# First loads on two queues, a bank for each of the first stages, and the second batch's Q behind the first scores

## The chip, the cores and the metric

The kernel runs on one core of one Trainium2 chip. The metric is the device time of one execution in microseconds. TensorE (PE in the rows) multiplies and transposes, VectorE (DVE) reduces, ScalarE (ACT) exponentiates and copies, GpSimd (POOL) does elementwise work, and SyncE (SP) issues most DMAs. The engines work through their own instruction lists in order and wait for each other by semaphores.

## The reference

A cross-attention block and a mixture-of-experts block on x of 4 x 512 rows of 256:

```python
kp = k @ Wk.T + bk                       # k = v = ctx_1024
qp = q @ Wq.T + bq                       # q = layernorm(x)
att = softmax(einsum('bhqd,bhkd->bhqk', qh, kh) / sqrt(16))     # 16 heads of 16
x = x + (einsum('bhqk,bhkd->bhqd', att, vh) reshaped) @ Wc.T + bc
n = layernorm(x)
s = softmax(n @ router_w.T + router_bias); top 4 of 32 experts, weights normalised
x = x + sum_j w_j * expert_j(n) + (silu(n @ sgate.T) * (n @ sup.T)) @ sdown.T
```

## The kernel before, in words

**Attention.** Each batch has 16 heads. Q and K are computed in fp32 and split into three bf16 parts. ACT adds the bias twice (lines 849 and 850), DVE (batch 0) or POOL (later batches) makes the second and third part (lines 414 to 416), SP stores the parts to DRAM (line 482) and copies them back as stacked operands: for batch 0 in halves of heads, six copies each (line 491), for later batches in twelve copies (line 504). A product over 96 such rows then has nearly fp32's accuracy.

**Units and slots.** A unit is one head and a quarter of the keys or queries: 16 units to a group of four heads, 256 in all. For each unit TensorE computes the scores twice. The first product (line 679, into `m_bank`) serves only the row maxima, which DVE reduces (line 1260). When the 16 maxima of a group are there, DVE splits and turns them round (line 1132), and SP copies them in four small DMAs (line 512) into three extra rows of the operand. The second product (line 667, into `s_bank`) then yields scores already less their maximum; ACT exponentiates them (line 881), and a third product (line 693) multiplies by the values. In slot s TensorE issues the scores of unit s and the maxima of unit s + 25, and every fourth slot the products with the values. Score unit 16 needs the maxima's rows of group 1.

**What sets the order.** The order of every engine is written out by hand: all of them run the same loop over slots, and `stage_plan` puts the other stages into slots. A stage is K(b, c) or Q(b, c), a half of a projection, four pieces on TensorE (line 608); NT(b, c), the transposes of half of the normalised x (line 614); and the stages behind attention. Each engine does its share of a stage at its slot or the next. Before slot -25 nothing but stages runs. All stages use one PSUM bank, `misc`, one after the other: TensorE waits for `misc_free` before each. The maxima use three banks, the scores three, `o_bank` one.

**SP's list.** SP first issues the loads: wk, context of batch 0 transposed (`ctxT`) and plain (`ctxn`), x of batch 0, the biases, wq, small ones, then x of batches 1 to 3 and the rest. In slot order it then stores the parts of each K and Q, issues the next context's load behind K(b, 1), the stack copies, the rows of maxima of group g in slot 16 g - 7, and for batch 1 the stack copies every second slot from slot 8 on.

**The opening.** x(0) has to be landed, its statistics taken (line 1151), normalised (line 1138) and transposed before Q(0, 0). The product for the maxima of unit 0 waits for both first halves, K(0, 0) and Q(0, 0), stacked.

## Time and profile before

| | us |
|---|---|
| median of 3 runs | 591.74 (586.51 to 595.52) |
| the profiled execution | 591.25 |
| its span, first to last instruction | 589.5 |
| mean granted TensorE clock | 0.962 |
| busy: PE, DVE, ACT, POOL | 518.2, 385.9, 311.5, 288.2 |
| slot 0's score product starts | 61.84 |
| slot 16's score product starts | 75.76 |

The span is shown by engine: a row of the timeline gives start and duration, and in square brackets how long the engine had been idle before it and who ended the wait. Rows with "SPq" are DMA issues; their duration is that of issuing, and the landing is later. A granted clock of 1.00 is 2.4 GHz, one of 0.50 is 1.2 GHz. Several pieces are merged into one row with "x4".

### The profile page before, as it was taken

Reading aid. Unit: us, or ns where it says so; the run is one execution under the profiler, and the core shown is the slowest. Engines: PE = TensorE matmul, PEld = TensorE weight load, DVE = VectorE, ACT = ScalarE, POOL = GpSimd, SP = SyncE. Lnnn points to the kernel's source line nnn. Section 1 sums busy time; section 2 is a strip of 40 time slices with the busy share of each in tenths; the row PEclk is TensorE's granted clock in tenths of the full one; section 3 lists DMA queues with packets and bytes.
Section 4 is the critical chain, followed back from the end, with each engine's and each line's share of the span. In section 5 each row is a group of like instructions: output and inputs, shape, how many; then the busy total and the mean of one; then the engine's idle time right before and its main releaser. Section 6 shows DMA issues by size and latency. Waiting matters only on the chain. (4 is left out here: it accounts for less than half of the span.)

```text
span 589.5 us, 11274 instructions
## 1 busy us (share of the span) xinstructions
PE 518.2 (88%) x2811; PEld 300.5 (51%) x2812; DVE 385.9 (65%) x1240; ACT 311.5 (53%) x641; POOL 288.2 (49%) x385
## 2 busy tenths in 40 slices
PE   2667899998999889989989898989999999999980
PEld 0222223333434233423423565549999999998650
DVE  2547697768978779789765138236666666665386
ACT  1222566575565555646677122127777777777100
POOL 4626441160813482604261057716777777777352
PEclk9968799998999899989999999989999999999996
DMA  8475262026400168101101994955555556554692
GB/s 235 158 226 168 89 154 55 29 90 171 107 2 29 54 199 244 58 1 58 38 31 56 425 412 160 302 183 148 173 173 173 168 169 182 169 174 140 251 412 78
DMA packets 60233, 90.58 MB, mean 154 GB/s; under 512 B 8390, under 2 KB 50982, under 8 KB 59686
## 3 DMA queue, kind: packets, MB, share of 16 engines
q1 hardware_dynamic: 50214, 66.69, 37.1%
q0 software_dynamic: 7680, 21.37, 10.1%
q10 hardware_dynamic: 2304, 2.10, 1.0%
q8 instruction: 16, 0.26, 0.2%
q14 instruction: 19, 0.16, 0.1%
HBM read 55.56 MB, written 34.28 MB: 152 GB/s over the span
## 5 line engine op out<-in xcount | busy, mean ns | idle before, releaser
L1260 DVE TENSOR_REDUCE mx<-m_bank 128x1 f32<-128x512 f32 x256 | 164.1, 681 | 55.1 <-PE m_bank L679 54.2
L881 ACT ACTIVATE weights<-s_bank 128x512 f32<-128x512 f32 x256 | 141.6, 603 | 89.2 <-PE s_bank L667 88.4
L679 PE MATMUL m_bank<-weights 96*128 96x512 bf16 x256 | 102.3, 406 | 19.3 <-DVE mx L1260 14.1
L1085 POOL DMA_INDIRECT choice_rows<-late,dest_k x96 | 94.4, 983 | 33.9 <-POOL dest_k L1077 23.4
L667 PE MATMUL s_bank<-weights 99*128 99x512 bf16 x256 | 98.8, 393 | 8.8 <-DMA weights<-mturn 7.7
L786 PE MATMUL m_bank<-late,early 128*128 128x128 f32 x768 | 103.0, 278 | 0.1
L786 PEld LDWEIGHTS m_bank<-late,early 128*128 128x128 f32 x768 | 94.8, 194 | 0.4 <-ACT early L912 0.3
L1046 POOL DMA_INDIRECT slot_rows<-xrow,slot_i x64 | 62.5, 977 | 44.6 <-DVEq L1251 25.0
L693 PE MATMUL o_bank<-weights 128*32 128x512 f32 x512 | 70.0, 619 | 0.0
L679 PEld LDWEIGHTS m_bank<-weights 96*128 96x128 bf16 x256 | 29.5, 115 | 67.9 <-DVE mx L1260 45.4
L667 PEld LDWEIGHTS s_bank<-weights 99*128 99x128 bf16 x256 | 26.0, 102 | 68.2 <-ACT weights L881 33.8
L1376 DVE TENSOR_TENSOR late<-m_bank,late 128x128 f32<-128x128 f32 x96 | 28.0, 292 | 49.2 <-ACT late L923 49.1
L912 ACT COPY early<-weights 128x512 f32 x96 | 58.3, 609 | 1.4 <-DVE early L1347 1.4
L414 POOL TENSOR_TENSOR early<-early 128x512 f32<-128x512 f32 x12 | 13.9, 1157 | 74.9 <-ACT early L850 74.9
L899 ACT ACTIVATE early<-s_bank 128x512 f32<-128x512 f32 x16 | 9.6, 597 | 74.0 <-PE m_bank L729 74.0
L1021 POOL TENSOR_SCALAR rstd<-mv 128x4 f32<-128x4 f32 x8 | 1.9, 234 | 94.1 <-DVE mv L1157 94.1
L608 PE MATMUL misc<-early,late 128*128 128x512 f32 x64 | 37.4, 714 | 10.1 <-DMA early<-in_ctxT 6.4
L1365 DVE COPY late<-s_bank 128x256 f32<-128x256 f32 x96 | 40.2, 418 | 0.3 <-PE s_bank L776 0.3
L1347 DVE TENSOR_TENSOR early<-m_bank,early 128x512 f32<-128x512 f32 x16 | 11.0, 690 | 43.6 <-ACT early L899 37.5
L776 PE MATMUL s_bank<-ident,late 128*128 128x128 f32 x192 | 37.0, 275 | 2.4 <-DMA late<-slot_rows 2.3
L776 PEld LDWEIGHTS s_bank<-ident,late 128*128 128x128 f32 x192 | 27.0, 142 | 12.8 <-DVE early L1347 3.1
L933 ACT ACTIVATE late<-s_bank,chosen 128x256 f32<-128x256 f32 x48 | 22.8, 474 | 16.6 <-DVE chosen L1379 11.6
(158 smaller groups left out, 761.0 us busy)
## 6 DMA issues: line engine op xcount, KB each, us to landing
late<-slot_rows SPq DMA_DIRECT2D x96, 134.0 KB
weights<-in_wall SPq DMA_DIRECT2D x4, 3072.0 KB, 20.2
weights<-parts SPq DMA_DIRECT2D x36, 256.0 KB, 4.9
weights<-choice_rows SPq DMA_DIRECT2D x16, 512.0 KB, 11.8
parts<-early SPq DMA_DIRECT2D x16, 384.0 KB, 2.6
slot_rows<-zeros SPq DMA_DIRECT2D x33, 134.0 KB, 3.0
weights<-parts SPq DMA_DIRECT2D x24, 128.0 KB, 2.6
early<-in_ctxT SPq DMA_DIRECT2D x4, 512.0 KB, 5.4
```

Source lines behind the costliest of these rows:

```text
L608: mm = pe.matmul(misc[:, :], w[:, i, c * P:(c + 1) * P], act[:, i, :], start=i == 0, stop=i == C - 1)
L667: pe.matmul(s_bank[s % S_BANKS][:, :], ks[b % 2][0:ROWS, h, t * P:(t + 1) * P], qs[b % 2][0:ROWS, h, :], start=True, stop=True).then_inc(s ...
L679: pe.matmul(m_bank[n % M_BANKS][:, :], qs[b % 2][0:SHIFT_ROW, h, t:T:QT], ks[b % 2][0:SHIFT_ROW, h, :], start=True, stop=True).then_inc(m_ ...
L693: mm = pe.matmul(o_bank[0][32 * j:32 * (j + 1), :], vaug[b % 2][:, t, h + j, :], expo[(first + j) % P_RING], start=t == 0, stop=t == QT - 1)
L776: mm = pe.transpose(s_bank[r % 2][:, i * P:(i + 1) * P], xg[:, r, i * P:(i + 1) * P], ident[:, :])
L786: mm = pe.matmul(m_bank[q][:, a * P:(a + 1) * P], gate_up[q][:, 2 * i + a, :], xT[q][:, i, :], start=i == 0, stop=i == C - 1)
L881: act.activation(expo[s % P_RING], s_bank[s % S_BANKS][:, :], ACT.Exp, scale=SCALE).then_inc(exp_done, 1)
L912: act.copy(gate_up[r % 2], weights[:, bass.ds(w, 2 * C * EH)].rearrange("p (c n) -> p c n", c=2 * C))\
L1046: pool.indirect_dma_start(slot_rows, bass.IndirectOffsetOnAxis(ap=slot_i[:, n:n + 1], axis=0), xrow[:, t, :], None).then_inc(scattered, 16)
L1085: pool.indirect_dma_start(choice_rows, bass.IndirectOffsetOnAxis(ap=dest_k[r][:, 0:1], axis=0), yo[:, r, :], None).then_inc(z_out[r], 16)
L1260: dve.tensor_reduce(mx[:, g % 2, t * GH + j:t * GH + j + 1], m_bank[n % M_BANKS][:, :], AX.X, ALU.max, negate=True).then_inc(m_done, 1)
L1365: dve.tensor_copy(xT[r % 2], s_bank[r % 2][:, 0:D].rearrange("p (c t) -> p c t", c=C)).then_inc(x_rdy, 1)
```

## The change

- The first loads are issued by two engines. ACT now issues x(0), the two biases, x(1) and bc; SP issues wk, ctxT, wq, ctxn and the rest. bc has a semaphore of its own, for which POOL's bias addition waits instead of the last of SP's loads.
- ACT loads its function table by an exponential of three elements ahead of everything.
- The first eight stages (now with NT(1, 0) and NT(1, 1)) go round over five banks (the three of the scores, `o_bank`, `misc`) and wait only for the stage five back. Slot 0's score waits for all eight.
- K(1, 0) goes from slot -20 to slot -22, K(1, 1) from -16 to -14, Q(1, 0) from -11 to 2, and Q(1, 1) from -4 to 7.
- Of the six stack copies of Q(0, 0) ACT issues three, behind its bias additions for K(0, 1).

```diff
--- before.py
+++ after.py
@@ -59,6 +59,8 @@
...
 LAG = 3
+OPENING, OPENING_BANKS = 8, 5
 S_BANKS, M_BANKS = 3, 3
@@ -87,10 +89,10 @@
...
-    for u, stage in enumerate((("K", 0, 0), ("NT", 0, 0), ("NT", 0, 1), ("Q", 0, 0), ("K", 0, 1), ("Q", 0, 1))):
-        put(-AHEAD - 6 + u, *stage)
-    for u, stage in ((-25, ("NT", 1, 0)), (-23, ("NT", 1, 1)), (-20, ("K", 1, 0)), (-16, ("K", 1, 1)),
-                     (-11, ("Q", 1, 0)), (-4, ("Q", 1, 1))):
+    for u, stage in enumerate((("K", 0, 0), ("NT", 0, 0), ("NT", 0, 1), ("Q", 0, 0), ("K", 0, 1), ("Q", 0, 1),
+                               ("NT", 1, 0), ("NT", 1, 1))):
+        put(-AHEAD - OPENING + u, *stage)
+    for u, stage in ((3 - AHEAD, ("K", 1, 0)), (11 - AHEAD, ("K", 1, 1)), (2, ("Q", 1, 0)), (7, ("Q", 1, 1))):
         put(u, *stage)
@@ -399,6 +403,13 @@
...
+        opening_ring = s_bank + [o_bank[0], misc]
+        def stage_bank(*stage):
+            no = STAGE_NO[stage]
+            return opening_ring[no % OPENING_BANKS] if no < OPENING else misc
         def projection_no(b, name, c):
@@ -415,6 +426,21 @@
...
+        def load_x(eng, b):
+            eng.dma_start(xres[:, b * QT:(b + 1) * QT, :],
+                          x[b * T:(b + 1) * T, :].rearrange("(k p) d -> p k d", p=P)).then_inc(ld_x[b], 16)
+        def stack_share(eng, b, name, c, blocks):
+            n = projection_no(b, name, c)
+            eng.wait_ge(parts_out[n % 2], 16 * (n // 2 + 1))
+            dst, which = (qs[b % 2], Q_PART) if name == "Q" else (ks[b % 2], K_PART)
+            for i in blocks:
+                eng.dma_start(dst[i:SHIFT_ROW:BLOCKS, c * H // C:(c + 1) * H // C, :],
+                              parts_d[b, int(name == "Q"), which[i], c * P:(c + 1) * P].rearrange("(h d) t -> d h t", d=HD))\
+                    .then_inc(opnd_first[c], 16)
         def load_numbers(eng, ap, top, why):
@@ -454,25 +480,16 @@
...
-            def load_x(b):
-                sp.dma_start(xres[:, b * QT:(b + 1) * QT, :],
-                             x[b * T:(b + 1) * T, :].rearrange("(k p) d -> p k d", p=P)).then_inc(ld_x[b], 16)
             sp.dma_start(wk[:, :, :], wkT.rearrange("(c p) n -> p c n", p=P)).then_inc(ld_wk, 16)
             load_ctx(0)
+            sp.dma_start(wq[:, :, :], wqT.rearrange("(c p) n -> p c n", p=P)).then_inc(ld_wq, 16)
             load_values(0)
-            load_x(0)
-            sp.dma_start(bk_s[:, :], bk).then_inc(ld_b, 16)
-            sp.dma_start(bq_s[:, :], bq).then_inc(ld_b, 16)
-            sp.dma_start(wq[:, :, :], wqT.rearrange("(c p) n -> p c n", p=P)).then_inc(ld_wq, 16)
             sp.wait_ge(ones_rdy, 1)
...
                 sp.dma_start(ks[i][SHIFT_ROW:ROWS, :, :], ones[:, :].unsqueeze(1).to_broadcast([3, H, T])).then_inc(ones_in, 16)
-            load_x(1)
-            load_x(2)
-            load_x(3)
+            load_x(sp, 2)
+            load_x(sp, 3)
             sp.dma_start(wc[:, :, :], wcT.rearrange("(c p) n -> p c n", p=P)).then_inc(ld_wc, 16)
-            sp.dma_start(bc_s[:, :], bc).then_inc(ld_wc, 16)
             sp.dma_start(rw_s[:, :, :], rwT.rearrange("(c p) n -> p c n", p=P)).then_inc(ld_wc, 16)
@@ -481,16 +498,6 @@
...
                              part[n % 2][:, :, :]).then_inc(parts_out[n % 2], 16)
-            def stack_half(b, name, c):
-                n = projection_no(b, name, c)
-                sp.wait_ge(parts_out[n % 2], 16 * (n // 2 + 1))
-                dst, which = (qs[b % 2], Q_PART) if name == "Q" else (ks[b % 2], K_PART)
-                for i, s in enumerate(which):
-                    sp.dma_start(dst[i:SHIFT_ROW:BLOCKS, c * H // C:(c + 1) * H // C, :],
-                                 parts_d[b, int(name == "Q"), s, c * P:(c + 1) * P].rearrange("(h d) t -> d h t", d=HD))\
-                        .then_inc(opnd_first[c], 16)
@@ -520,7 +527,8 @@
...
                         if b == 0:
-                            stack_half(b, name, c)
+                            shared = (name, c) == ("Q", 0)
+                            stack_share(sp, b, name, c, range(BLOCKS // 2 if shared else BLOCKS))
                             if (name, c) == ("K", 1):
@@ -593,8 +601,11 @@
...
                 no = STAGE_NO[(name, *arg)]
-                if no:
+                bank = stage_bank(name, *arg)
+                if no >= OPENING:
                     pe.wait_ge(misc_free, no)
+                elif no >= OPENING_BANKS:
+                    pe.wait_ge(misc_free, no - OPENING_BANKS + 1)
                 if name in ("K", "Q"):
@@ -605,13 +616,13 @@
...
                     for i in range(C):
-                        mm = pe.matmul(misc[:, :], w[:, i, c * P:(c + 1) * P], act[:, i, :], start=i == 0, stop=i == C - 1)
+                        mm = pe.matmul(bank[:, :], w[:, i, c * P:(c + 1) * P], act[:, i, :], start=i == 0, stop=i == C - 1)
                 elif name == "NT":
...
                     for t in range(QT):
-                        mm = pe.transpose(misc[:, t * P:(t + 1) * P], xrow[:, b * QT + t, c * P:(c + 1) * P], ident[:, :])
+                        mm = pe.transpose(bank[:, t * P:(t + 1) * P], xrow[:, b * QT + t, c * P:(c + 1) * P], ident[:, :])
                 elif name == "YT":
@@ -660,6 +671,7 @@
...
                         pe.wait_ge(ones_in, 32)
+                        pe.wait_ge(misc_free, OPENING)
                     if s % UNITS == 0:
@@ -846,12 +858,15 @@
...
                     bias = (bk_s if name == "K" else bq_s)[:, c:c + 1]
-                    act.activation(full[n % 2][:, :], misc[:, :], ACT.Identity, bias=bias).then_inc(full_rdy, 1)
-                    act.activation(part[n % 2][:, 0, :], misc[:, :], ACT.Identity, bias=bias).then_inc(misc_free, 1)
+                    bank = stage_bank(name, *arg)
+                    act.activation(full[n % 2][:, :], bank[:, :], ACT.Identity, bias=bias).then_inc(full_rdy, 1)
+                    act.activation(part[n % 2][:, 0, :], bank[:, :], ACT.Identity, bias=bias).then_inc(misc_free, 1)
+                    if (b, name, c) == (0, "K", 1):
+                        stack_share(act, 0, "Q", 0, range(BLOCKS // 2, BLOCKS))
                 elif name == "NT":
...
                     act.wait_ge(misc_full, through(name, *arg))
-                    act.copy(xnT[:, c, :], misc[:, :]).then_inc(misc_free, 1)
+                    act.copy(xnT[:, c, :], stage_bank(name, *arg)[:, :]).then_inc(misc_free, 1)
                 elif name == "AT":
@@ -864,6 +879,15 @@
...
                 act.activation(logits[:, :, :], logits[:, :, :], ACT.Exp).then_inc(r_exp, 1)
+            load_x(act, 0)
+            act.dma_start(bk_s[:, :], bk).then_inc(ld_b, 16)
+            act.dma_start(bq_s[:, :], bq).then_inc(ld_b, 16)
+            load_x(act, 1)
+            act.dma_start(bc_s[:, :], bc).then_inc(ld_bc, 16)
+            act.wait_ge(ones_rdy, 1)
+            act.activation(warm[:, :], ones[:, 0:1], ACT.Exp)
@@ -1024,7 +1048,7 @@
...
                         pool.wait_ge(norm1, 1)
-                        pool.wait_ge(ld_wc, 64)
+                        pool.wait_ge(ld_bc, 16)
                         add_bias(0)
```

Left out are the declarations of `warm` and `ld_bc`, and the wait for `ld_wc`, whose count goes from 64 to 48, as bc left it.

How the lists of the engines change, at three places.

SP, from the rows of maxima of group 0 (first `mturn`) to those of group 1 (second). `parts<-early` is a store of a projection's parts, `early<-in_ctxn` the load of a context, `weights<-parts` a stack copy. Before:

```order
L482 DMA parts<-early 128x3x512 [waits split]
L512 DMA weights<-mturn 3x4x128 [waits msp]
L512 DMA weights<-mturn 3x4x128 x3
L482 DMA parts<-early 128x3x512 [waits split]
L455 DMA early<-in_ctxn 128x4x256 [waits v_rdy]
L504 DMA weights<-parts 16x16x512 [waits parts_out1,parts_out0]
L512 DMA weights<-mturn 3x4x128 [waits msp]
L512 DMA weights<-mturn 3x4x128 x3
```

After:

```order
L519 DMA weights<-mturn 3x4x128 [waits msp]
L519 DMA weights<-mturn 3x4x128 x3
L499 DMA parts<-early 128x3x512 [waits split] x2
L481 DMA early<-in_ctxn 128x4x256 [waits v_rdy]
L511 DMA weights<-parts 16x16x512 [waits parts_out1,parts_out0]
L519 DMA weights<-mturn 3x4x128 [waits msp]
L519 DMA weights<-mturn 3x4x128 x3
```

Before, the rows of group 0 stood between the stores of Q(1, 0) and Q(1, 1); now both stores stand behind them, and ahead of the rows of group 1.

TensorE, the maxima of the first 25 units (`m_bank`) with the projections (`early,late` inputs) among them. Before, from K(1, 0) to the last maxima ahead of slot 0:

```order
L608 MATMUL misc<-early,late 128x512 [waits ld_wk,ld_cT,misc_free]
L608 MATMUL misc<-early,late 128x512
L679 MATMUL m_bank<-weights 128x512 [waits m_done] x4
L608 MATMUL misc<-early,late 128x512 [waits ld_wk,ld_cT,misc_free]
L608 MATMUL misc<-early,late 128x512
L679 MATMUL m_bank<-weights 128x512 [waits m_done] x5
L608 MATMUL misc<-early,late 128x512 [waits ld_wq,misc_free]
L608 MATMUL misc<-early,late 128x512
L679 MATMUL m_bank<-weights 128x512 [waits m_done] x7
L608 MATMUL misc<-early,late 128x512 [waits ld_wq,misc_free]
L608 MATMUL misc<-early,late 128x512
L679 MATMUL m_bank<-weights 128x512 [waits m_done] x3
```

After, from the maxima behind K(1, 0) to Q(1, 0):

```order
L691 MATMUL m_bank<-weights 128x512 [waits m_done] x8
L619 MATMUL misc<-early,late 128x512 [waits ld_wk,ld_cT,misc_free]
L619 MATMUL misc<-early,late 128x512
L691 MATMUL m_bank<-weights 128x512 [waits m_done] x13
L679 MATMUL s_bank<-weights 128x512 [waits shift0,misc_free,ones_in]
L691 MATMUL m_bank<-weights 128x512 [waits m_done]
L679 MATMUL s_bank<-weights 128x512
L691 MATMUL m_bank<-weights 128x512 [waits m_done]
L679 MATMUL s_bank<-weights 128x512
L691 MATMUL m_bank<-weights 128x512 [waits m_done]
L619 MATMUL misc<-early,late 128x512 [waits ld_wq,misc_free]
L619 MATMUL misc<-early,late 128x512
```

The two Q stages (those that wait for `ld_wq`) left the stretch of maxima; Q(1, 0) stands behind the third pair of scores and maxima, and Q(1, 1) behind the eighth.

ACT, from the bias additions of Q(0, 0) on. Before:

```order
L849 ACTIVATE early<-misc,bq_s 128x512 [waits misc_full]
L850 ACTIVATE early<-misc,bq_s 128x512
L849 ACTIVATE early<-misc,bk_s 128x512 [waits parts_out0,split,misc_full]
L850 ACTIVATE early<-misc,bk_s 128x512
L849 ACTIVATE early<-misc,bq_s 128x512 [waits parts_out1,split,misc_full]
L850 ACTIVATE early<-misc,bq_s 128x512
L854 COPY early<-misc 128x512 [waits misc_full] x2
```

After:

```order
L862 ACTIVATE early<-o_bank,bq_s 128x512 [waits misc_full]
L863 ACTIVATE early<-o_bank,bq_s 128x512
L862 ACTIVATE early<-misc,bk_s 128x512 [waits parts_out0,split,misc_full]
L863 ACTIVATE early<-misc,bk_s 128x512
L440 DMA weights<-parts 16x8x512 [waits parts_out1]
L440 DMA weights<-parts 16x8x512 x2
L862 ACTIVATE early<-s_bank,bq_s 128x512 [waits parts_out1,split,misc_full]
L863 ACTIVATE early<-s_bank,bq_s 128x512
L869 COPY early<-s_bank 128x512 [waits misc_full] x2
```

The bias additions of Q(0, 1) now stand behind three DMA issues, the first of which waits until Q(0, 0)'s parts are stored.

## Rows read from the trace of the kernel before

**Rows 1.** the page, part 1: busy time, share of the span, instructions.
```profile
PE 518.2 (88%) x2811; PEld 300.5 (51%) x2812; DVE 385.9 (65%) x1240; ACT 311.5 (53%) x641; POOL 288.2 (49%) x385
```

**Rows 2.** timeline, 0 to 24 us: start, duration, engine, line, tiles [idle before <- releaser].
```profile
1.29 0.46 SPq L450 DMA_DIRECT2D early<-in_ctxT  x1
...
2.30 0.51 SPq L458 DMA_DIRECT2D xres<-in_x  x1
...
6.39 3.78 PE L608 MATMUL misc<-early,late 128*128 128x512 f32 x4 [6.39 <-DMA early<-in_ctxT]
...
10.54 1.41 DVE L1151 BATCH_NORM_STATS2 stats<-xres 128x6 f32<-128x256 f32 x4 [9.05 <-DMA xres<-in_x]
...
11.59 1.28 ACT L849 ACT_TABLE_LOAD   x1 [11.45 <-DMA bq_s<-in_bq]
...
15.43 1.09 PE L614 MATMUL misc<-ident,xrow 128*128 128x128 f32 x4 [5.26 <-issue]
...
19.03 3.68 PE L608 MATMUL misc<-early,late 128*128 128x512 f32 x4 [0.72 <-ACT early L854]
```

**Rows 3.** timeline, 24 to 62 us.
```profile
26.03 0.37 SPq L482 DMA_DIRECT2D parts<-early  x1
...
28.56 3.78 SPq L491 DMA_DIRECT2D weights<-parts  x6
...
33.02 0.49 SPq L450 DMA_DIRECT2D early<-in_ctxT  x1
...
34.23 0.62 PE L679 MATMUL m_bank<-weights 96*128 96x512 bf16 x1 [4.84 <-DMA weights<-parts]
...
39.07 3.75 PE L608 MATMUL misc<-early,late 128*128 128x512 f32 x4
...
43.22 2.48 DVE L1260 TENSOR_REDUCE mx<-m_bank 128x1 f32<-128x512 f32 x4 [2.87 <-PE m_bank L679]
...
44.21 1.95 PE L608 MATMUL misc<-early,late 128*128 128x512 f32 x4
...
49.63 1.37 SPq L482 DMA_DIRECT2D parts<-early  x2
...
52.88 0.46 DVE L1132 STREAM_TRANSPOSE mturn<-msplit 128x128 bf16<-128x128 bf16 x1
...
57.58 3.06 SPq L512 DMA_DIRECT2D weights<-mturn  x4
...
61.84 0.58 PE L667 MATMUL s_bank<-weights 99*128 99x512 bf16 x1 [3.87 <-DMA weights<-mturn]
```

**Rows 4.** DMA issues from 1.2, 2.2, 17 and 33 us: KB each, us to landing.
```profile
early<-in_ctxT SPq DMA_DIRECT2D x1, 512.0 KB, 5.1
...
xres<-in_x SPq DMA_DIRECT2D x1, 512.0 KB, 8.1
...
parts<-early SPq DMA_DIRECT2D x1, 384.0 KB, 3.5
...
early<-in_ctxT SPq DMA_DIRECT2D x1, 512.0 KB, 6.0
```

**Rows 5.** timeline, 62 to 140 us.
```profile
68.65 0.38 PE L679 MATMUL m_bank<-weights 96*128 96x512 bf16 x1
...
75.76 0.39 PE L667 MATMUL s_bank<-weights 99*128 99x512 bf16 x1 [0.49 <-DMA weights<-mturn]
...
125.31 1.88 PE L608 MATMUL misc<-early,late 128*128 128x512 f32 x4
...
127.38 5.36 SPq L482 DMA_DIRECT2D parts<-early  x2
```

**Rows 6.** windows: busy us (instructions) by engine, granted clock, DMA share, GB/s.
```profile
8.00:10.00 2.00, 2.00 (x3) 0.34 (x1) 0.00 (x0) 0.00 (x0) 0.00 (x0) 1.00 0.95 303
34.00:36.00 2.00, 1.77 (x7) 1.20 (x7) 1.12 (x2) 0.27 (x1) 0.00 (x0) 0.50 0.87 246
66.00:68.00 2.00, 2.00 (x13) 0.56 (x11) 1.73 (x4) 1.65 (x3) 0.20 (x1) 0.78 0.32 87
```

More of the change, by code:

```diff
@@ L267, in build @@
         msplit = sb("msplit", [P, QT, 32], BF16)
+        warm = sb("warm", [3, 1])
         msparts = [msplit[:, :, s * GH:(s + 1) * GH] for s in range(3)]
@@ L326, in build @@
         ld_wc = sem("ld_wc")
+        ld_bc = sem("ld_bc")
         idents = sem("idents")
@@ L626, in stage @@
                     pe.wait_ge(misc_free, through("AT", b, 1))
-                    pe.wait_ge(ld_wc, 64)
+                    pe.wait_ge(ld_wc, 48)
                     for t in range(2):
```

## The prediction

> **Names.** K(b,c), Q(b,c) are the projections of batch b, half c; NT(b,c) the transposes of the normalised x. s0, s16 are the products "scores" (line 667) of slot 0 and 16; n0, n4 the products "maxima" (line 679), which run 25 ahead. A product of four pieces takes 1.95 us or 3.75 us, as TensorE's clock is high (2.4 GHz) or low (1.2 GHz). (In the opening the record shows a granted clock of 1.00 [rows 6] though the products take the longer time [rows 2]; there I keep the measured durations.)
>
> **What bounds the kernel now.** I read the shares first, then the timeline of the first 62 us, the DMA landings, the clock by stretch, and the timeline up to s16. TensorE is busy for 88% of the span [rows 1], but not at the start, and the change touches only the start: everything from slot 16 on keeps its order. So the question is how much earlier, or later, s16 begins; what comes behind is a chain that I let move by the same amount.
>
> The opening is a chain of hand-overs [rows 2]. x(0) lands at 10.4 (DVE idle 9.05 us for it), its transposes start 5.0 us later at 15.43, Q(0,0) at 19.03 takes 3.68. From there [rows 3]: Q(0,0)'s end at 22.71, its parts stored at 26.03 (3.3 later), back at 28.56 (2.5 later), six copies issued in 3.78 (0.63 each), n0 at 34.23. K(1,0) starts at 39.07, when the context of batch 1, issued at 33.02 with a landing time of 6.0, is there [rows 3, 4]: 33.0 + 6.0 = 39.0. So this load, not the bank, holds it. Then the maxima reduce at 0.62 each (2.48 for 4), the group's maxima are turned round at 52.88 + 0.46 = 53.34, but SP issues them only at 57.58: it stood in its order behind the store of Q(1,0). They land 4.26 later and s0 starts at 61.84 [rows 3]. From s0 to s16 at 75.76 it is 13.9 us, with 0.49 of idle for the same kind of rows [rows 5].
>
> **The opening loads.** Before, 768 KB (wk and the context) are landed at 1.29 + 5.1 = 6.4, and 1,792 KB at 2.30 + 8.1 = 10.4 [rows 2, 4]: 256 KB per us. x(0) is now first of ACT's queue. If both queues get equal shares at the same total rate, x(0) lands when 1,024 KB are through, at 7.4, and the context when 1,280 KB are, at 8.4. Bounds: x(0) between 6.4 and 10.4, the context between 6.4 and 8.4. I take the equal share at an unchanged total: with one queue the DMA engines are already busy for 0.95 of the time from 8 to 10 us [rows 6]. Then K(0,0) runs 8.4 to 12.2; x(0) + 5.0 = 12.4 for NT(0,0). With a bank each, the two NTs run without the 0.7 us pause between them: 2.2 + 0.7 for the last copy, Q(0,0) starts at 15.3 instead of 19.03 and ends at 19.0. The table load (1.28 us at 11.59) [rows 2] moves ahead of all this; I cost it at nothing, as K(0,0)'s parts waited for the normalisation anyway; without that cover it would be 1.3. The other loads keep their bytes; their cost is inside the rate.
>
> The Trainium skill, "DMA: Bandwidth & Descriptors", section "Issuing engines are not separate DMA queues", says that starting copies from several engines saves only the time to start them, since all run on the same engines. By that the loads as a whole end no sooner, and the issue of x(0) is only 1.5 us earlier.
>
> K(0,0)'s parts: 12.2 + 1.4 (ACT) + 2.0 (DVE) = 15.6, landed 3.5 later [rows 4] at 19.1, six issues to 22.9. Q(0,0)'s parts would be ready at 19.0 + 3.3 = 22.3, so SP is 0.6 late with them: store at 22.9, back at 25.4. Now the six copies go three and three over SP and ACT: 1.9 us instead of 3.8, ended 27.3; n0 1.9 later as before, at **29.2, 5.0 earlier**. ACT waits with these issues in front of Q(0,1)'s bias additions; nobody needs those before 29.
>
> **The maxima.** SP then stores K(0,1) and issues the context of batch 1 at 27.9; landed at 33.9 (6.0). K(1,0), now behind n3, runs at the low clock as in [rows 3, 6] to 37.6; the next reduction starts at 38.3. Eight of them at 0.62 reach 43.2; K(1,1) behind n11 starts at 41.8 (three banks of lead), ends at 43.8 and costs 1.2 us of DVE's time. n12 to n16 and turning the maxima (5 x 0.62 + about 1.2) end at 48.8. SP's order has K(1,1)'s store ahead: product end to store issue was 50.6 - 46.2 = 4.4 (second of two in 1.37 from 49.63) [rows 3], so 48.2, then the context of batch 2, 49.3. The maxima's rows go out at 49.3; + 4.26 and some 0.3 for the load ahead of them in the ring: **s0 at 53.8, 8.0 earlier**. Here the removal of Q(1,0) and Q(1,1) from the maxima pays: no SP wait of 4.2 us.
>
> **What the moved Qs cost.** Q(1,0) sits behind slot 2, Q(1,1) behind slot 7, on TensorE, ACT, POOL and SP. TensorE: before the change it stood idle ahead of n0 and ahead of s0 (4.84 and 3.87 us [rows 3]) and the clock was low behind both: 0.50 from 34 to 36, and after s0 until within the stretch of 66 to 68, whose mean is 0.78 [rows 6]. I take it as low again behind s0, so 3.7 for Q(1,0) less about 0.5, as the low stretch passes meanwhile; before, s0 to the end of n32 is 69.0 - 61.8 = 7.2 [rows 3, 5], so Q(1,1) starts at s0 + 10.4. SP: the rows of maxima of group 1 (slot 9), without which s16 can't start, now stand behind the store of Q(1,1), a 512 KB load and one stack copy. A Q in the running pipeline shows the length of that: product from 125.31, store issued at 127.38 + 5.36 - 0.37 = 132.37, that is 7.06 [rows 5]: product, ACT's turn, three POOL passes. So the store goes at s0 + 17.5, three issues of 0.6 (1.7), and 4.26 to land: **s16 at s0 + 23.4 instead of s0 + 13.9**. TensorE itself would be there at 13.4 + 3.2 + 1.9 = s0 + 18.5, so it stands for 4.9 us. Behind an idle of this length I expect the low clock once more. Behind s0 it lasted some 5 us, and 5 us of products at half speed lose up to 2.5; DVE and ACT hide part of it. I put 1.5 us, bounds 0 and 2.5.
>
> **Sum.** -8.0 (s0) + 9.5 (s0 to s16) + 1.5 (clock) = +3.0 us. The profiled execution took 591.25 (span 589.5 and 1.75 around it): 594.3. The median of the runs, 591.74, is 0.5 higher than that execution, well inside their scatter.
>
> **Rivals.**
> 1. *The rows of group 1 are not late.* Against it stands SP's order; for it, that 7.06 holds a wait of ACT for other work. Without the stall: 594.3 - 4.9 - 1.5 = 587.9. Chance 0.15.
> 2. *The clock stays high* in K(1,0) and Q(1,0), since TensorE's idle before n0 shrinks from 4.84 to about 2 us (Q(0,1) ends near 25, NT(1,0) and NT(1,1) near 27). -1.8 - 1.2 - 1.5: 589.8; with rival 1, 583 or so. Chance 0.15.
> 3. *x(0) lands no earlier*, because the engines are full anyway. Then Q(0,0) gains 0.7 instead of 3.7 and all behind it 3.0 less: 597.3. For it: DMA runs at its limit from the start; against: x(0) is no longer fourth in one ring. Chance 0.1. The skill's sentence above is on its side.
> 4. *Low clock throughout*: K(1,1) and Q(1,1) at 3.75 too, a second stretch after the stall: +1.8 + 1.8 + 1.9, 599.8. Chance 0.07.
> 5. *Slower by over 2%: SP's backlog is handed on.* Behind group 1's rows stand the other eleven stack copies, 0.6 each. If group 2's rows (slot 25) are late too by 4.9, and group 3's, it is 594.3 + 9.8 = 604. It decides once SP reaches slot 25 later than slot 25 is due: SP is free at about s16, needs some 8 issues (5 us), and has 9 slots (7.5 us); so it would take 2.5 us more. Chance 0.03.
> The forecast has 0.5.
>
> **Range and chances.** The forecast alone spans 590 to 599 (x(0) from 6.4, clock cost 0 to 2.5). With rivals 1 to 4, 8 in 10 lie in 584 to 601. About 2% (12 us) is what a measurement can tell from no change. Over 2% faster needs rivals 1 and 2 and a faster opening: 0.05; over 2% slower rival 5: 0.04; within 2%: 0.91.
>
> **What would show it.** In the new profile: x(0)'s statistics start near 7.4 and K(0,0) near 8.4; Q(0,0) near 15.3; n0 near 29; K(1,0) waits for the context's landing near 34; s0 near 54; an idle of some 5 us of TensorE just before s16, released by the rows of maxima, with s16 near 77; after it a low clock. I am wrong if s16 starts without that idle, or if the time behind s16 changes by more than 2 us.

## The result, and the profile after

The changed kernel took **598.46 us** (median of 4 runs, 596.68 to 600.18), the kernel before, beside it, 591.24 (4 runs, 586.51 to 595.52). The ratio is 1.012, with a 95% interval of 1.009 to 1.016: slower, by more than the scatter and by less than 2%. The forecast was 594.3, in a range of 584 to 601. The profiled execution took 596.68, with a span of 594.9 (before 589.5). All executions ran in the same, faster state but one of e7's ten, which counts in its median and not in its ratio.

The page of the changed kernel, part 1 and the group of score products in part 5 (busy us, mean ns of one | idle of the engine ahead of them, and what ended it), and last the same group of the kernel before:

```profile
PE 517.6 (87%) x2811; PEld 298.8 (50%) x2812; DVE 388.2 (65%) x1240; ACT 310.4 (52%) x642; POOL 288.8 (49%) x385
...
L679 PE MATMUL s_bank<-weights 99*128 99x512 bf16 x256 | 98.4, 392 | 11.2 <-DMA weights<-mturn 10.2
...
L667 PE MATMUL s_bank<-weights 99*128 99x512 bf16 x256 | 98.8, 393 | 8.8 <-DMA weights<-mturn 7.7
```

The work is that of [rows 1]: 518.2 us of TensorE before, 517.6 now. So the 5.4 us of span are waiting or overlap that was lost, and the other rows say where to look: TensorE waits for the rows of maxima (mturn), for 10.2 us instead of 7.7. That wait sums over all groups and so hides what moved inside it: ahead of s0 it shrank from 3.87 to 1.40, ahead of s16 it grew from 0.49 to 5.89. The timeline shows both.

The timeline of the changed kernel, 0 to 34 us (start, duration, engine, line, operation, tiles [idle before <- releaser]), answering to [rows 2] and the head of [rows 3]:

```profile
3.94 1.28 ACT L890 ACT_TABLE_LOAD   x1 [3.81 <-issue]
...
5.75 1.40 DVE L1175 BATCH_NORM_STATS2 stats<-xres 128x6 f32<-128x256 f32 x4 [4.25 <-DMA xres<-in_x]
...
7.56 3.55 PE L619 MATMUL s_bank<-early,late 128*128 128x512 f32 x4 [7.56 <-DMA early<-in_ctxT]
...
10.94 1.04 PE L625 MATMUL s_bank<-ident,xrow 128*128 128x128 f32 x8
...
13.42 1.99 PE L619 MATMUL o_bank<-early,late 128*128 128x512 f32 x4 [1.45 <-ACT early L869]
...
14.40 0.37 SPq L499 DMA_DIRECT2D parts<-early  x1
...
21.16 3.88 SPq L440 DMA_DIRECT2D weights<-parts  x6
...
25.09 0.59 SPq L499 DMA_DIRECT2D parts<-early  x1
...
28.05 2.12 ACTq L440 DMA_DIRECT2D weights<-parts  x3
...
30.56 0.49 SPq L476 DMA_DIRECT2D early<-in_ctxT  x1
...
33.08 2.01 PE L691 MATMUL m_bank<-weights 96*128 96x512 bf16 x4 [6.15 <-DMA weights<-parts]
```

The front of the opening is as much earlier as was wanted, and more: the statistics of x(0) start at 5.75 instead of 10.54, and Q(0,0) at 13.42 instead of 19.03. Then look at the two SP rows in the middle: K(0,0)'s parts are stored at 14.40, and their stack copies start at 21.16. Q(0,0) had been ready for long (its product ended at 15.41), but SP stores it only at 25.09, 0.9 before the 26.03 of before. n0, at 34.23 before, starts at 33.08. Of 5.6 us gained at Q(0,0), 1.15 reach the maxima.

What held SP is in the DMA views of the changed kernel, of the issues from 14, 0.5 and 30 us (KB each, us to landing); [rows 4] has the first as 3.5:

```profile
parts<-early SPq DMA_DIRECT2D x1, 384.0 KB, 6.7
...
xres<-in_x ACTq DMA_DIRECT2D x1, 512.0 KB, 4.9
...
early<-in_ctxT SPq DMA_DIRECT2D x1, 512.0 KB, 5.9
```

The last of SP's loads in the opening is rb. Its timeline and DMA rows, first of the kernel before, then of the changed kernel:

```profile
13.88 0.89 SPq L477 DMA_DIRECT2D rb_s<-in_rb  x1
rb_s<-in_rb SPq DMA_DIRECT2D x1, 16.0 KB, 6.2
...
11.68 1.60 SPq L494 DMA_DIRECT2D rb_s<-in_rb  x1
rb_s<-in_rb SPq DMA_DIRECT2D x1, 16.0 KB, 8.7
```

So these loads are through at 20.1 before and at 20.4 now. K(0,0)'s parts land just behind them in both kernels, at 17.27 + 3.5 = 20.8 and at 14.40 + 6.7 = 21.1: issuing the store 2.9 us earlier did not land it earlier.

The same timeline, 36 to 80 us:

```profile
36.52 3.75 PE L619 MATMUL misc<-early,late 128*128 128x512 f32 x4 [1.42 <-issue]
...
51.69 0.46 DVE L1156 STREAM_TRANSPOSE mturn<-msplit 128x128 bf16<-128x128 bf16 x1
...
52.18 3.06 SPq L519 DMA_DIRECT2D weights<-mturn  x4
...
56.45 0.58 PE L679 MATMUL s_bank<-weights 99*128 99x512 bf16 x1 [1.40 <-DMA weights<-mturn]
...
65.45 1.88 PE L619 MATMUL misc<-early,late 128*128 128x512 f32 x4
...
67.53 5.36 SPq L499 DMA_DIRECT2D parts<-early  x2
...
68.89 0.47 DVE L1156 STREAM_TRANSPOSE mturn<-msplit 128x128 bf16<-128x128 bf16 x1
...
72.93 0.49 SPq L481 DMA_DIRECT2D early<-in_ctxn  x1
...
73.54 0.62 SPq L511 DMA_DIRECT2D weights<-parts  x1
...
74.20 2.97 SPq L519 DMA_DIRECT2D weights<-mturn  x4
...
78.91 0.61 PE L679 MATMUL s_bank<-weights 99*128 99x512 bf16 x1 [5.89 <-DMA weights<-mturn]
```

For group 0 the hand-over is now clean: turned at 52.15, issued at 52.18 (in [rows 3] it was 53.34 and 57.58), s0 at 56.45, 5.4 earlier. For group 1 it is the reverse. Its maxima are turned at 69.36. SP issues them at 74.20, because the two stores that begin at 67.53 are those of Q(1,0) and Q(1,1), and the second could go only at 72.52, when POOL had its parts; the load and one stack copy follow. s16 starts at 78.91 with 5.89 us of idle ahead of it.

The windows of the changed kernel behind that idle (busy us and instructions of PE, PEld, DVE, ACT, POOL, then granted clock, DMA share, GB/s):

```profile
76.00:78.00 2.00, 0.00 (x0) 0.00 (x0) 0.00 (x0) 0.00 (x0) 0.00 (x0) 0.50 0.67 212
...
80.00:82.00 2.00, 2.00 (x8) 0.49 (x10) 1.68 (x3) 1.34 (x3) 0.00 (x0) 0.50 0.79 191
82.00:84.00 2.00, 2.00 (x13) 0.56 (x6) 0.77 (x2) 0.89 (x2) 0.00 (x0) 0.90 1.11 262
```

Every engine but SP stands from 76 to 78, and the clock is granted at 0.50 (1.2 GHz) then and in 80 to 82, and at 0.90 on the mean of the next stretch. s16 to s32 took 16.15 us, against 14.50 before.

The account, by the start of score products in the timelines of both kernels:

| | before | after | difference |
|---|---|---|---|
| s0 | 61.84 | 56.45 | -5.4 |
| s16 | 75.76 | 78.91 | +3.2 |
| s32 | 90.26 | 95.06 | +4.8 |
| s64 | 122.47 | 127.69 | +5.2 |
| s240 | 308.81 | 314.23 | +5.4 |
| span | 589.5 | 594.9 | +5.4 |

5.2 of the 5.4 us are in by s64. The medians differ by 7.2; the 1.8 more lie within the scatter of single executions (9 us among those of before).

### The profile page after: what moved, and what is told of

The parts are those of the page before. It is cut to its first block and busy times, and to the rows that moved or that the text cites. A ratio compares the mean times of both kernels' runs of the same rounds, so it can differ in the third digit from the quotient of the medians.

```text
span 594.9 us, 11275 instructions
## 1 busy us (share of the span) xinstructions
PE 517.6 (87%) x2811; PEld 298.8 (50%) x2812; DVE 388.2 (65%) x1240; ACT 310.4 (52%) x642; POOL 288.8 (49%) x385
## 5 line engine op out<-in xcount | busy, mean ns | idle before, releaser
L679 PE MATMUL s_bank<-weights 99*128 99x512 bf16 x256 | 98.4, 392 | 11.2 <-DMA weights<-mturn 10.2
L798 PE MATMUL m_bank<-late,early 128*128 128x128 f32 x768 | 101.6, 275 | 0.6 <-ACT early L936 0.6
L798 PEld LDWEIGHTS m_bank<-late,early 128*128 128x128 f32 x768 | 93.4, 192 | 1.0 <-ACT early L936 0.8
L691 PEld LDWEIGHTS m_bank<-weights 96*128 96x128 bf16 x256 | 29.2, 115 | 71.5 <-DVE mx L1284 48.5
L788 PE MATMUL s_bank<-ident,late 128*128 128x128 f32 x192 | 36.5, 273 | 1.4 <-DVE early L1371 1.4
L741 PE MATMUL s_bank<-xn2T,early 128*128 128x512 f32 x64 | 31.2, 610 | 0.0
```

Source lines behind the costliest of these rows:

```text
L679: pe.matmul(s_bank[s % S_BANKS][:, :], ks[b % 2][0:ROWS, h, t * P:(t + 1) * P], qs[b % 2][0:ROWS, h, :], start=True, stop=True).then_inc(s ...
L691: pe.matmul(m_bank[n % M_BANKS][:, :], qs[b % 2][0:SHIFT_ROW, h, t:T:QT], ks[b % 2][0:SHIFT_ROW, h, :], start=True, stop=True).then_inc(m_ ...
L741: mm = pe.matmul(bank[:, :], w[:, i, c * P:(c + 1) * P], xn2T[:, i, b * T:(b + 1) * T], start=i == 0, stop=i == C - 1)
L788: mm = pe.transpose(s_bank[r % 2][:, i * P:(i + 1) * P], xg[:, r, i * P:(i + 1) * P], ident[:, :])
L798: mm = pe.matmul(m_bank[q][:, a * P:(a + 1) * P], gate_up[q][:, 2 * i + a, :], xT[q][:, i, :], start=i == 0, stop=i == C - 1)
```

## The experiments

Each kernel is the changed kernel with one edit, unless said, and leaves out nothing of the work. Medians stand beside those of the kernel before on the same chip: 591.34 for e1 to e4, 591.54 for e5 to e8, 590.93 for e9 to e12.

### SP's order (e1, e2, e3, e11)

**e1_rows_first.** SP turns to group 1's rows before it waits for Q(1,1)'s parts:

```diff
+                        if (name, b, c) == ("Q", 1, 1):
+                            shift_rows(1)
                         store_parts(b, name, c)
...
-                if s in ROW_SLOT:
+                if s in ROW_SLOT and ROW_SLOT[s] != 1:
```

> The changed kernel with one edit: SP issues the rows of maxima of group 1 ahead of the store of Q(1,1), not behind it. Theory A (SP's order makes the loss): in the changed kernel the maxima were turned round at 69.36 us and TensorE was through at 73.0, so rows issued at 69.4 land near 73.6; the idle before s16 shrinks from 5.89 to about 0.6 us, s16 starts near 73.6 instead of 78.91, and the low clock behind it goes too (1.65 us between s16 and s32). Span 594.9 - 5.3 - 1.6 = 588.0. Theory B (the two Q products among the scores cost by themselves, on TensorE and ACT): the wait only changes its name, s16 stays behind 77 and the span at 593 or more.

Measured: 590.56, ratio 0.999 (0.996 to 1.002). The timeline of e1:

```profile
66.52 0.36 SPq L499 DMA_DIRECT2D parts<-early  x1
67.88 0.47 DVE L1158 STREAM_TRANSPOSE mturn<-msplit 128x128 bf16<-128x128 bf16 x1
68.38 2.94 SPq L519 DMA_DIRECT2D weights<-mturn  x4
71.52 0.37 SPq L499 DMA_DIRECT2D parts<-early  x1
...
72.83 0.39 PE L681 MATMUL s_bank<-weights 99*128 99x512 bf16 x1 [0.82 <-DMA weights<-mturn]
```

The rows go out 0.03 us after they are turned, and Q(1,1)'s store still finds its parts only just ready (71.52). s0 to s16 falls from 22.46 to 16.75, the idle from 5.89 to 0.82, and s16 itself takes 0.39 instead of 0.61, with a granted clock of 1.00 from 72 to 76 us: the low stretch is gone too. At s64 e1 is 7.5 us ahead of the changed kernel. So this one place in SP's order makes the whole loss against the kernel before. From s0 to s16 e1 still takes 2.8 us more than the kernel before (13.92), with the two products among the scores.

**e2_q_back.** Q(1,0) and Q(1,1) at slots -11 and -4 again:

```diff
-    for u, stage in ((3 - AHEAD, ("K", 1, 0)), (11 - AHEAD, ("K", 1, 1)), (2, ("Q", 1, 0)), (7, ("Q", 1, 1))):
+    for u, stage in ((3 - AHEAD, ("K", 1, 0)), (11 - AHEAD, ("K", 1, 1)), (-11, ("Q", 1, 0)), (-4, ("Q", 1, 1))):
```

> The changed kernel with Q(1,0) and Q(1,1) put back to slots -11 and -4; all else of the change stays. Both theories A and B: s0 goes back by some 5 us to 61 or 62, as SP again holds the rows of group 0 behind Q(1,0)'s store, and s0 to s16 takes 13.9 us again. s16 near 75.5, span near 590. If the rest of the change had cost something beyond slot 16, the span would stay over 592.

Measured: 592.08, ratio 1.002 (0.999 to 1.005). s0 to s16 is 12.9 with 0.59 of idle, so the stall is gone with the Qs. But s0 is at 61.61, where it was before any change: with its two products back in the stretch of maxima (timeline of e2: Q(1,0)'s product at 49.00, K(1,1)'s at the low clock) the group is turned only at 56.60. The time came as expected and the reason did not: SP issues the rows at 56.63, so Q(1,0)'s store did not hold them; the maxima themselves were late. Without the move, the rest of the change gains nothing that can be measured.

**e3_q_only.** The kernel before with the Q move and nothing else:

```diff
-                     (-11, ("Q", 1, 0)), (-4, ("Q", 1, 1))):
+                     (2, ("Q", 1, 0)), (7, ("Q", 1, 1))):
```

> The kernel before with only Q(1,0) and Q(1,1) moved to slots 2 and 7. The rows of group 0 no longer wait for Q(1,0)'s store (4.2 us) and the maxima lose one product among them (0.7): s0 at 57.0 instead of 61.84. s0 to s16 as in the changed kernel, 22.5 instead of 13.9: s16 at 79.5, and 1.6 for the low clock behind it. Span 589.5 + 3.7 + 1.6 = 594.8, so the move of the Qs alone makes the whole loss, and the other parts together bring about nothing. If the other parts had brought 3 us or more, this run would be slower than 597.

Measured: 597.40, ratio 1.010 (1.006 to 1.013); s0 59.45, s0 to s16 22.4. Its timeline at s16:

```profile
71.61 0.47 DVE L1132 STREAM_TRANSPOSE mturn<-msplit 128x128 bf16<-128x128 bf16 x1
...
76.92 2.97 SPq L512 DMA_DIRECT2D weights<-mturn  x4
...
81.81 0.61 PE L667 MATMUL s_bank<-weights 99*128 99x512 bf16 x1 [6.07 <-DMA weights<-mturn]
```

The Q move alone makes the whole stall, 6.07 us, and the loss. (Its statistics of x(0) start at 12.53 instead of 10.54, so its s0 is not to be read closely.)

**e11_q_rows_first.** e3 with e1's two lines. It tells whether the Q move is bad in itself or by its place in SP's order.

> The kernel before with Q(1,0) and Q(1,1) moved to slots 2 and 7 and group 1's rows of maxima issued ahead of Q(1,1)'s store. Against e3 (s0 at 59.45, s16 22.4 later, idle 6.07) only SP's order differs. Theory A: s0 to s16 16.8 us as in e1, idle under 1; from an s0 of 57 to 59.5 that is s16 at 74 to 76.3, the span 1 to 2 us under before's 589.5 and the ratio at or below 1.000 instead of 1.0095. Theory B (the products cost by themselves): s0 to s16 stays over 20 us.

Measured: 590.84, ratio 1.001 (0.998 to 1.004); s0 to s16 16.3, idle 0.41. Against e3, where only SP's order differs, it is 6.6 us; against before it is nothing: of the 3.7 us gained at s0, 2.4 are lost again up to s16 (74.50, before 75.76), where the two products now stand. (x(0) was late here too, its statistics at 12.18.)

### The opening (e4, e5, e12, e6, e7)

**e4_loads_late.** SP issues x(2), x(3), wc, rw and rb only behind the store of Q(0,1):

```diff
-            load_x(sp, 2)
-            load_x(sp, 3)
...
+                        if (name, b, c) == ("Q", 0, 1):
+                            late_loads()
```

> The changed kernel with x(2), x(3), wc, the router's weights and bias (1.3 MB) issued by SP behind the store of Q(0,1) instead of in the opening. Theory C (K(0,0)'s parts, 6.76 us from issue to landing, stood behind these loads in the same ring): they land 3 us after 14.4, the first stack copies go out near 17.5 instead of 21.16, Q(0,0)'s store near 21.4 instead of 25.09, n0 near 29 instead of 33.08, s0 near 53. The stall before s16 stays as it hangs on Q(1,1): s16 near 75.5 and the span near 591.5. Rival D (the context of batch 1 or the late loads hold K(1,0) instead): n0 comes earlier but s0 moves by less than 1 us, span 594 to 595.

Measured: 595.36, ratio 1.007 (1.004 to 1.009); s0 54.07, s16 76.34 with 5.85 of idle. The DMA view of e4, from 16 us, and its timeline:

```profile
parts<-early SPq DMA_DIRECT2D x1, 384.0 KB, 2.5
```

```profile
13.49 2.39 POOL L1042 TENSOR_TENSOR xres<-xres,bc_s 128x1024 f32<-128x1024 f32 x1 [4.28 <-DMA bc_s<-in_bc]
...
13.71 2.72 DVE L427 TENSOR_TENSOR early<-early 128x512 bf16<-128x512 f32 x1
...
16.45 0.39 SPq L500 DMA_DIRECT2D parts<-early  x1
...
19.00 3.86 SPq L440 DMA_DIRECT2D weights<-parts  x6
```

K(0,0)'s parts land in 2.5 us instead of 6.7, with those five loads no longer ahead of them. But they are stored 2.05 later than in the changed kernel, since the last DVE pass over them took 2.72 us instead of 0.69: POOL's bias addition to x(0) had begun 0.22 earlier. So s0 gains 2.4, not the whole 4.2.

**e5_rows_and_loads.** The edits of e1 and e4 together.

> The two edits of e1 and e4 together on the changed kernel: group 1's rows ahead of Q(1,1)'s store, and x(2), x(3), wc, router weights and bias issued behind the store of Q(0,1). If the stall before s16 and the late K(0,0) parts are separate losses, their gains add: s0 near 54.1 as in e4, s16 16.8 us later as in e1, near 70.9; against e1's span of 585.8 it is 2.1 less, 583.7. If the stall's removal already used up the opening's slack, the span stays at 585.8.

Measured: 589.85, ratio 0.995 (0.993 to 0.998). Here the two engines met as in e4, but DVE was first, by 0.01 us. The timeline of e5:

```profile
13.50 0.69 DVE L427 TENSOR_TENSOR early<-early 128x512 bf16<-128x512 f32 x1
13.51 2.90 POOL L1044 TENSOR_TENSOR xres<-xres,bc_s 128x1024 f32<-128x1024 f32 x1 [4.45 <-DMA bc_s<-in_bc]
```

Now it is POOL's addition that takes longer, 2.90 instead of some 2.35, while the three passes took 0.69, 0.43 and 0.69, and the parts were stored at 14.21 and their copies started at 16.76: n0 at 29.32, s0 at 52.19, s16 at 69.97. s0 is 9.7 before that of the kernel before. The span is only 1.6 shorter: this execution took 189.9 us from s64 to s240, where before and the changed kernel took 186.3 and 186.5. The late loads by themselves don't cost that: e6 and e12 have them too, and took 186.6 and 186.5. What else made this execution longer there isn't known.

**e12_bias_on_split.** e5, with POOL's addition made to wait for K(0,0)'s bias pass on ACT, so that it must fall on DVE's passes:

```diff
                         pool.wait_ge(ld_bc, 16)
+                        pool.wait_ge(full_rdy, 1)
                         add_bias(0)
```

> e5, but POOL's bias addition to x(0) (2.4 us) is made to wait for K(0,0)'s first bias addition on ACT, so that it falls into DVE's splitting of K(0,0) in every execution. Theory E (DVE's passes with two inputs in SBUF stand still while POOL works): the three passes take some 3.5 us instead of 1.8 to 2.0, K(0,0)'s store goes out near 16 instead of 14.2, and n0 near 31 instead of 29.3. Rival: the 2.72 us pass of e4 had another cause; then the passes stay at 0.69, 0.43 and 0.69.

Measured: 588.64, ratio 0.995 (0.992 to 0.998). The timeline of e12:

```profile
13.88 2.34 POOL L1044 TENSOR_TENSOR xres<-xres,bc_s 128x1024 f32<-128x1024 f32 x1 [4.77 <-DMA bc_s<-in_bc]
13.95 2.83 DVE L427 TENSOR_TENSOR early<-early 128x512 bf16<-128x512 f32 x1
...
16.80 0.39 SPq L500 DMA_DIRECT2D parts<-early  x1
```

The collision can be called up: 2.83 instead of 0.69, the store 2.6 later than in e5, n0 at 32.02, 2.7 later. In the median it can't be told from e5, whose own median is higher. So the collision is shown, and its worth for the whole is not.

**e6_bias_late.** e5, with that addition behind the normalisation of x(1), out of the way of K(0,0)'s passes (`add_bias(0)` moved to the next step of POOL's program).

> e5, and POOL adds bc to x(0) behind the normalisation of x(1) instead of ahead of it. Theory E: with bc on ACT's queue this 2.4 us pass of POOL falls into DVE's splitting of K(0,0), one of whose passes took 2.72 us in e4 instead of 0.69 (and 1.56 in the changed kernel, in Q(0,0)'s). Then here all three passes take 0.4 to 0.7, K(0,0)'s store goes out at 14.4 instead of 16.45, lands 2.6 later, and n0 and s0 come 2 us earlier than in e5: s0 near 52, span near 581.7. Rival: DVE is slow for another reason (a DMA writing the same memory); then the pass stays over 1.5 us and nothing moves.

Measured: 587.44, ratio 0.990 (0.984 to 0.995). Passes of 0.69, 0.43, 0.69, store 14.67, n0 29.43. In the profiled executions that is what e5 had too (29.32), as DVE was first there, so the 2 us that were expected against e5 could not show. s0 was expected near 52 and came at 55.02, for K(1,1) took 3.44 us at the low clock, which the timeline of e6 shows, against 1.88 in the changed kernel:

```profile
40.32 3.44 PE L624 MATMUL misc<-early,late 128*128 128x512 f32 x4
```

**e7_ctx_early.** e6, with the context of batch 1 loaded by ACT's queue as soon as K(0,1) has read the old one (issued at 17.28), not by SP behind K(0,1)'s store.

> e6, and the context of batch 1 is loaded by ACT behind the bias additions of Q(0,0) (near 17 us) instead of by SP behind K(0,1)'s store (near 28). Theory F: this load holds K(1,0), and together with K(0,1)'s store it delays the landing of the last stack copies (3.4 us instead of 1.9). Then K(1,0) starts right behind n3, at n0 + 2.0 instead of n0 + 2.6, n0 comes about 1 us earlier, and s0 some 1.5 us earlier than in e6. Rival G: the 512 KB collide with K(0,0)'s parts and stack copies near 17 to 22 us, n0 comes 1 to 2 us later, and nothing is gained.

Measured: 587.35, ratio 0.993 (0.989 to 0.996). K(1,0) followed the maxima without waiting for a load (32.25 against 36.52), s0 came at 51.58 and s16 at 68.99. But the load had its price: Q(0,0)'s stack copies started at 25.24 instead of 24.05 in e6, and n0 was 1.0 later. In the medians no difference to e6 can be measured. e6 and e7 have the lowest medians, 0.7 to 1.0% under the kernel before; their intervals overlap with those of e5 and e12.

### The small parts (e8, e9, e10)

**e8_no_share.** All six stack copies of Q(0,0) on SP:

```diff
-                            shared = (name, c) == ("Q", 0)
+                            shared = False
...
-                    if (b, name, c) == (0, "K", 1):
-                        stack_share(act, 0, "Q", 0, range(BLOCKS // 2, BLOCKS))
```

> The changed kernel with all six stack copies of Q(0,0) issued by SP, none by ACT. If the share is worth its three issues (1.9 us): the last copy is issued near 31.9 instead of 30.2, n0 near 34.7 instead of 33.1, the context's load and K(1,0) 1.9 later, s0 near 58.3 and the span near 596.8. If the copies' landing is held by the DMA engines' load instead, n0 moves by less than 0.5, though K(1,0) still comes later by up to 1.9.

Measured: 599.98, ratio 1.012 (1.007 to 1.018). n0 came 1.1 later (34.21) and the context of batch 1 was issued 2.3 later (32.89), so K(1,0) (38.80) and s0 (58.74) too; 0.4 of each was there already at Q(0,0)'s store (25.50 against 25.09). In the ratio the difference to the changed kernel lies inside both intervals.

**e9_one_bank.** Every stage in `misc` again, with the old wait for the one bank.

> The changed kernel with all stages in the bank misc, one after the other, as before. If the five banks matter: NT(0,1) waits for NT(0,0)'s copy and K(0,1) for Q(0,0)'s bias additions, Q(0,0) starts some 0.8 us later (near 14.3 instead of 13.42) and its parts are ready near 20.3 instead of 19.5. But Q(0,0)'s store waits on SP for the stack copies of K(0,0) until 25.1 anyway, so n0 stays near 33.1 and the span near 594.9. Rival: K(0,1) comes so late that ACT's and SP's later work moves, n0 over 34.

Measured: 597.63, ratio 1.010 (1.006 to 1.015). The timeline of e9:

```profile
15.23 3.56 PE L617 MATMUL misc<-early,late 128*128 128x512 f32 x4 [0.72 <-ACT early L867]
...
23.92 2.44 POOL L1037 TENSOR_TENSOR xres<-xres,bc_s 128x1024 f32<-128x1024 f32 x1 [0.18 <-POOL xrow L1056]
24.20 2.45 DVE L426 CAST early<-early 128x512 bf16<-128x512 f32 x1
25.12 0.59 SPq L499 DMA_DIRECT2D parts<-early  x1
...
33.55 1.12 PE L623 MATMUL misc<-ident,xrow 128*128 128x128 f32 x4 [0.68 <-ACT early L867]
34.46 2.04 PE L689 MATMUL m_bank<-weights 96*128 96x512 bf16 x4
```

Without the banks Q(0,0) starts 1.8 later and takes 3.56 us, not 1.99, so it ends 3.4 later. Its parts are stored at 25.12, as with the banks at 25.09: SP was the one that was late, and this part of the banks' gain ends in SP's queue. But n0 starts at 34.46, 1.4 later than with the banks, as the rival had it: TensorE comes to n0 straight from NT(1,1), which had to wait for ACT to empty the bank of NT(1,0). In this execution s0 (55.59) is no later than in the changed kernel (56.45) for it, and the medians can't be told apart.

**e10_late_table.** The early exponential left out, so that the table is loaded with the first bias addition, as before.

> The changed kernel without the three-element exponential, so that the table load stands again at the first bias addition, behind its wait for the biases (landed near 9). It can then run from 9.2 to 10.5, still ahead of K(0,0)'s end at 11.1: nothing moves, span near 594.9. Rival: it starts only with the product's end, 1.3 us later for K(0,0)'s parts, store at 15.7 instead of 14.4, and as that store chain holds n0, n0 near 34.4.

Measured: 598.91, ratio 1.012 (1.007 to 1.017). The load of 1.28 us lies at 8.71, still ahead of K(0,0)'s end; K(0,0)'s parts are stored at 14.51 and n0 starts at 33.34 (33.08). The early load is worth nothing, as ACT was waiting there in any case. (s0 is 1.7 later; K(1,1) ran at the low clock in this execution.)

The earlier slot of K(1,0), the later one of K(1,1) and the loads on two queues were not tried each by itself.

## Why the prediction was right, and where it was not

**x(0) and the context.** Forecast 7.4 and 8.4 under equal shares, 10.4 before; the statistics started at 5.75 and K(0,0) at 7.56. The direction held, but both came earlier than forecast, x(0) even below its bound of 6.4. The working counted only the 768 KB that had landed by 6.4 us. The windows of the kernel before show 258 GB/s from 2 to 4 us and 247 from 4 to 6, so about 1,020 KB had moved by 6.0, since later loads were already under way; 1,024 KB is what x(0) needed by equal shares. It also left out x(1), which stands behind x(0) in ACT's queue: by equal shares of 256 KB per us that puts the context at 9.4 and not 8.4, where it landed at 7.5. x(0) was issued 1.5 us earlier and its statistics started 4.8 earlier, so its place in a queue was worth more than the instant of issue. The Trainium skill, "DMA: Bandwidth & Descriptors", section "Issuing engines are not separate DMA queues", which the prediction quotes, isn't contradicted: rb, the last of SP's opening loads, landed at 20.4, before at 20.1.

**Q(0,0).** Forecast 15.3 to 19.0, measured 13.42 to 15.41. It ran at the high clock, 1.99 instead of 3.68, which neither the sum nor a rival had. None of this earliness counted, as SP was not ready for its parts. K(1,0) (3.75) and Q(1,0) (3.36) ran low, as forecast, and K(1,0) waited for its context as forecast: 30.56 + 5.9 = 36.5.

**K(0,0)'s parts: the step that failed.** The sum took "landed 3.5 later" from [rows 4]. It was 6.7. The step took the 3.5 us as a duration that moves along with the issue. But before as after, the store stands in SP's ring behind the opening's loads, and these end at 20.1 and 20.4 whatever SP issues behind them: the parts landed at 20.8 and 21.1. With the same loads ahead of the store, issued at 14.46, 14.51 and 15.11 in e9, e10 and e8, their copies started at 21.21, 21.11 and 21.59. e4 showed the cause: with those loads moved, 2.5. (It took them out of the ring and off the DMA engines at once, and which of the two counts was not separated. In e7 a load of 512 KB from ACT's queue, issued at 17.28, went with 4.3 us from Q(0,0)'s store to its stack copies instead of 2.9 in e6, so the other queue's traffic counts too.) That the loads as a whole end no sooner stood in the prediction; it was not applied to this store. From here the miss runs through: stack copies 21.16 (19.1), Q(0,0)'s store 25.09 (22.9), n0 33.08 (29.2), the context's issue 30.56 (27.9), s0 56.45 (53.8). Of the 3.9 us at n0, 2.1 come from this landing (3.2 longer, issued 1.2 earlier than forecast) and the rest from slower hand-overs behind it (back after 2.95 instead of 2.5; the last copy landed 2.9 instead of 1.9 after its issue). The term "-8.0 (s0)" was mis-sized: **-5.4**. Behind n0 the chain was about right: 23.4 us to s0, forecast 24.6. e5, with a landing of 2.55, had n0 at 29.32, forecast 29.2, and s0 at 52.19.

**s0 to s16.** Forecast 23.4, measured 22.46. Q(1,1)'s product came at s0 + 9.0 (10.4), its store 7.07 later (7.06), the three issues took 1.68 (1.7), the landing 4.71 (4.26). The reading of SP's order was right, and e1, e3 and e11 show that it alone makes the loss. Idle ahead of s16: 5.89 for 4.9.

**The clock behind the idle.** 1.5 was put, 1.65 measured from s16 to s32, and 0.6 more up to s240, within what single executions differ. The kernels with the stall took 16.1 to 17.1 us from s16 to s32 (the changed kernel, e3, e4, e8, e9, e10), those without it 14.5 to 15.1, so this loss comes with the stall. That it is all the clock's is not shown: the windows show the low clock up to about 82 us, and the stack copies that SP had held run in the same stretch.

**The sum.** -5.4 + 8.5 + 1.65 + 0.6 = +5.4, for -8.0 + 9.5 + 1.5 = +3.0. The order of the kernels, "within 2%" and the range held, and the loss was found where it was forecast; its size was not, as the opening brought 2.6 us less than the sum had and the stall cost 1.0 less. The median lies 4.2 above the forecast, of which 2.4 are in this sum and the rest in the scatter of the executions on which it rests.

**The rivals.** 1 (rows not late) fell with SP's row at 74.20; its time, 587.9, would have been 6.4 below the forecast, and e1, which makes it true, is 7.9 below the changed kernel. 2 fell with K(1,0) at 3.75 and Q(1,0) at 3.36. 3 fell with x(0), though its reason, engines that are full anyway, is close to what held K(0,0)'s parts. 4 fell in this execution (K(1,1) and Q(1,1) took 1.88). 5 (backlog handed on) fell too: s32 waited 0.53.

## What to carry to other kernels

When a stage is moved in a program with in-order queues, write down for each queue what now stands behind the stage's wait: here a store that waited nearly 5 us for its parts held four small issues on which TensorE waited. An earlier start at the head of an opening is worth what its next urgent transfer allows, so urgent transfers want bulk loads behind them, not ahead. And where a transfer stands behind others in its ring, price the instant at which it lands, by when those ahead are through, and not a duration from its issue.

## What the runs showed of the hardware that was not expected

**DVE stands still beside an addition on POOL, or POOL beside DVE.** A DVE pass of 0.69 us with two inputs in SBUF took 2.72 (e4) and 2.83 (e12) when a POOL addition of 2.39 and 2.34 us had begun 0.22 and 0.07 before it. In both it ended 0.55 us after POOL did (16.43 - 15.88, 16.78 - 16.22): that is 0.14 less than the pass takes alone, and does not grow with the wait, so it looks as if it waits and then runs. In e9 a cast of 0.43 took 2.45 and ended 0.29 after POOL's addition, again 0.14 less. In the changed kernel the pass at 16.74 took 1.56 beside POOL's of 15.40 to 17.76, and ended 0.54 behind it. In e5 DVE was first by 0.01 us, its pass kept its 0.69, and POOL's addition took 2.90. The Trainium skill, "SBUF — State Buffer", section "Who interferes with whom", says that the two share a port pair, which whoever issues first keeps for its whole instruction while the other is fully blocked, and that casts and operations with two inputs in SBUF are among those concerned. The traces agree, in both orders of issue.

**One transfer, two landings.** 384 KB from SBUF landed after 6.7 us with 1.3 MB of loads issued just ahead of them and after 2.5 us without, and 512 KB (x(0)) landed after 4.9 us as the first of ACT's queue instead of 8.1 as the fourth of SP's [rows 4].

**The clock of one stage differs between kernels whose edits lie elsewhere.** K(1,1) took 1.88 in the changed kernel and 3.44 to 3.52 in e2, e6, e10 and e12. s0 came 1.7 us later in e10 than in the changed kernel and 2.8 later in e6 than in e5 with it, so the marks of single executions are weaker evidence here than SP's order and the medians. There is one profile of each kernel, so it isn't known whether the kernel or the execution decides it.
